# Issuing the copies of block 0's q rows from two engines, SyncE and ScalarE

### Which function is being tuned?

```python
x = x + 0.5 * ffn(layernorm(x))        # FFT, complex product, inverse FFT: one real matrix, plus bias
h = layernorm(x)                       # the second layer norm
latent = h @ Wc_down
q = (latent @ Wq_up).reshape(B, T, 16, 8)
kv = latent @ Wkv_up                   # one key and one value head of 8 for all 16 heads
att = softmax(causal(q @ k.T / sqrt(8)))
x = x + (att @ v).reshape(B, T, 128) @ Wc_proj
x = x + 0.5 * ffn(layernorm(x))
# x is (4, 1024, 128) float32
```

### What was edited?

SyncE issues block 0's copies for the first head pair (half 0) only. Those for the second head pair are issued by ScalarE, right behind its cast of the first part, each when its part is there. SyncE still issues all eight copies of block 1, now ordered by half.

```diff
+Q_LOADS = (0, 0, 2), (0, 5, 1), (1, 2, 2), (2, 4, 1)
 
         @block.sync
-            def load_q(c):
-                for a, term, copies in ((0, 0, 2), (0, 5, 1), (1, 2, 2), (2, 4, 1)):
-                    assert set(Q_TERMS[term:term + copies]) == {a}
+            def load_q(c, half):
+                for a, term, copies in Q_LOADS:
                     sp.wait_ge(q_made[a], c + 1)
-                    for f in range(PAIRS):
-                        row, of = HALF * f + HD * term, HALF * f
-                        sp.dma_start(q_sb[row:row + copies * HD, c, :, :, :].rearrange("r g i t -> r g (i t)"),
-                                     q_parts[c][of:of + copies * HD * GROUPS, a, :]).then_inc(q_loaded[c], 16)
+                    row, of = HALF * half + HD * term, HALF * half
+                    sp.dma_start(q_sb[row:row + copies * HD, c, :, :, :].rearrange("r g i t -> r g (i t)"),
+                                 q_parts[c][of:of + copies * HD * GROUPS, a, :]).then_inc(q_loaded[c], 16)
...
-            for c in range(BLOCKS):
-                load_q(c)
+            load_q(0, 0)
+            for half in range(PAIRS):
+                load_q(1, half)
...
         @block.scalar
+            def load_q_half():
+                for a, term, copies in Q_LOADS:
+                    act.wait_ge(q_made[a], 1)
+                    nc.scalar.dma_start(q_sb[HALF + HD * term:HALF + HD * (term + copies), 0, :, :, :]
+                                        .rearrange("r g i t -> r g (i t)"),
+                                        q_parts[0][HALF:HALF + copies * HD * GROUPS, a, :]).then_inc(q_loaded[0], 16)
...
                 elif name == "q":
                     act.wait_ge(full[name, key], 1)
                     bank = s1_bank[0] if key == 0 else misc[:, :]
                     copy(q_parts[key][:, 0, :], bank).then_inc(q_made[0], 1)
+                    if key == 0:
+                        load_q_half()
```

### What does the profiler show before the change?

How to read it: one execution, slowest core, us unless ns; L and a number is a source line. 1 busy time by engine, 2 the same in 40 slices (tenths; PEclk the granted TensorE clock), 3 DMA queues, 4 the chain that set the end, 5 groups by cost and what they waited for, 6 DMA issues and landing times.

```text
span 111.2 us, 2568 instructions; the slowest of 8 cores (107.0 to 111.2 us)
## 1 busy us (share of the span) xinstructions
PE 93.0 (84%) x1014; PEld 54.2 (49%) x1014; DVE 73.6 (66%) x161; ACT 54.5 (49%) x129; POOL 14.9 (13%) x51
## 2 busy tenths in 40 slices
PE   6746789892891899999996999899998999997950
PEld 6634769791470445454542344343453253355940
DVE  0058797395059678859999987999997442614531
ACT  2213324434500203538752877677767998990110
POOL 5008380033003101100010011001001001000200
PEclk9995556999755555569999999999999999999999
DMA  0960000012010200000000000000000000001001
GB/s 16 236 211 0 0 0 0 6 50 67 27 57 14 71 7 1 1 0 7 3 0 1 6 0 1 3 7 0 0 7 0 0 1 6 0 1 46 6 0 50
DMA packets 2140, 2.53 MB, mean 23 GB/s; under 512 B 464, under 2 KB 1744, under 8 KB 2128
## 3 DMA queue, kind: packets, MB, share of 16 engines
q1 hardware_dynamic: 1696, 1.61, 4.9%
q10 hardware_dynamic: 432, 0.76, 2.5%
HBM read 1.29 MB, written 0.26 MB: 14 GB/s over the span
## 4 chain that ended last, share of the span: by engine, by line
PE 59%; DVE 12%; DMA 9%; ACT 8%; SPq 5%; issue 5%; ACTq 0%; DVEq 0%
PE o_ps L694 16%; PE st L673 10%; PE s1p L651 9%; DMA x_sb<-in_x 5%; ACT probs L810 5%; PE st L520 5%; SPq L487 4%; DVE z L874 2%; PE misc L603 2%; PE s1p L656 2%; PE s1p L673 2%; DMA q_sb<-q_parts 2%; PE st L676 2%; DVE mx_late L979 2%; PE o_ps L615 2%
## 5 line engine op out<-in xcount | busy, mean ns | idle before, releaser
L810 ACT ACTIVATE probs<-st 128x512 f32<-128x512 f32 (+1 forms) x66 | 33.7, 551 | 16.7 <-PE st L676 12.4
L979 DVE TENSOR_REDUCE mx<-s1p 128x2 f32<-128x1024 f32 (+3 forms) x32 | 31.1, 1018 | 9.7 <-PE s1p L656 7.9
L694 PE MATMUL o_ps<-probs,v_sb 128*32 128x256 f32 (+3 forms) x384 | 24.2, 346 | 0.1
L673 PE MATMUL st<-q_sb,k_sb 50*128 50x512 bf16 (+3 forms) x80 | 21.2, 342 | 1.7 <-DMA q_sb<-mT 0.8
L651 PE MATMUL s1p<-k_sb,q_sb 48*128 48x512 bf16 (+3 forms) x96 | 21.1, 377 | 0.4 <-DMA q_sb<-q_parts 0.3
L694 PEld LDWEIGHTS o_ps<-probs,v_sb 128*32 128x32 f32 x384 | 8.9, 111 | 9.3 <-issue 5.8
L520 PE MATMUL st<-ones 128*128 128x128 bf16 x118 | 12.1, 280 | 1.0 <-DVE ones L992 1.0
L673 PEld LDWEIGHTS st<-q_sb,k_sb 50*128 50x128 bf16 x80 | 6.6, 97 | 12.2 <-ACT probs L810 8.5
L979 DVE TENSOR_REDUCE mx_late<-s1p 128x2 f32<-128x1024 f32 (+3 forms) x16 | 12.1, 809 | 0.1
L520 PEld LDWEIGHTS st<-ones 128*128 128x128 bf16 x118 | 10.1, 128 | 3.0 <-issue 1.8
L656 PE MATMUL s1p<-hide,eyes 64*128 64x128 bf16 x64 | 10.2, 252 | 0.0
(11 more groups left out here) (123 smaller groups left out, 96.0 us busy)
## 6 DMA issues: line engine op xcount, KB each, us to landing
x_sb<-in_x SPq DMA_DIRECT2D x2, 256.0 KB, 6.4
q_sb<-q_parts SPq DMA_DIRECT2D x8, 64.0 KB
first_sb<-in_first ACTq DMA_DIRECT2D x1, 320.0 KB, 6.1
q_sb<-q_parts SPq DMA_DIRECT2D x8, 32.0 KB
q_sb<-mT SPq DMA_DIRECT2D x16, 2.0 KB
out<-out_sb SPq DMA_DIRECT2D x2, 128.0 KB, 1.8
second_sb<-in_second ACTq DMA_DIRECT2D x1, 232.0 KB, 7.1
third_sb<-in_third ACTq DMA_DIRECT2D x1, 192.0 KB, 7.0
```

The costliest lines, as they stand in the source:

```text
L673: done = mm(st_bank[bank][:, off:off + P * (BSTEPS - first)], k_sb[rows, P * j:P * (j + 1)], q_sb[rows, c, g, first:, :].rearrange("r i t ...
L694: last = mm(o_ps[32 * h:32 * h + 32, QT * first:BLK_OWN], v_sb[:, j, :], pr, start=(e == 0 and n == 0), stop=(e == len(S2[c]) - 1 and n == ...
L810: nc.scalar.activation(probs[:, s % PROBS, f, 0:width], st_bank[item[2]][:, 0:width], ACT.Exp, scale=SCALE).then_inc(exp_done, 1)
L979: last = v.tensor_reduce(dst[:, :, i % BSTEPS], s1p[n % 2][:, :].rearrange("p (f w) -> p f w", f=PAIRS)[:, :, off:off + width], axis=AX.X, ...
```

### What were the times without the change?

| what | value |
|---|---|
| median of 3 runs | 113.03 us (113.01 to 113.26) |
| the profiled execution's own time | 113.2 us |
| its span on the slowest core (core 1) | 111.2 us |
| spans of the eight cores | 107.0 to 111.2 us |
| mean granted TensorE clock, core 1 | 0.860 |
| TensorE matmuls busy | 93.0 us (84%) |
| VectorE / ScalarE / GpSimd busy | 73.6 / 54.5 / 14.9 us |

### What was expected?

The prediction took block 1's chain through ScalarE's Ln to q to bound the first scores, with one dense chain behind: 113.03 + 2.5 = 115.5, plus 0.1 for the clock, gave 115.6 us, range 114.2 to 116.9.

### Did it help?

Slower: a run takes 2.7% more time than it did.

The changed kernel took 115.9 us (median of 4 runs, 115.64 to 117.69) against 113.15 us for the kernel before in the same comparison; the ratio is 1.0266, with a 95% interval of 1.0149 to 1.0384, so it is slower. The forecast was 115.6 us, range 114.2 to 116.9.

What follows compares the result with a forecast made beforehand.

Steps and rivals of the forecast that it cites:

- nearly nothing to gain: Block 0's first scores: block 1's q matmuls stand ahead until 29.86 us, so even free copies gain only about 0.2 us.
- as the prediction had reckoned: Block 0's q copies: the last would land near 28.3 us instead of 30.07 us.
- the loss comes through ScalarE's order: ScalarE executes in order, so its issues delay block 1's Ln; the scores start 2.4 to 2.6 us late.
- the wait for the third part of q, plus one issue: ScalarE before block 1's Ln: waits until 25.22 us, issues for 0.69 us; Ln near 25.9 us, 2.6 us later.
- the last one of the sum: From first scores to kernel end: the delay carried through, 113.03 + 2.5 = 115.5, plus 0.1 us for the clock.
- one dense chain: Work behind block 0's first scores: mostly one dense chain, so the 2.5 us delay is carried to the end.
- 0.1 us as an estimate: TensorE's longer pause: 0.1 us added for a clock that may fall earlier.
- the clock's term: The forecast's addition for TensorE's clock falling earlier during the longer pause: 0.1 us.
- The way to the other side that was named: TensorE's low stretch ending some 5 us earlier relative to the work returns 2.5 us: 113.0 us; faster overall had 0.04.

### Why was the prediction right, and where its sum was not?

The main cause of the measured loss is that ScalarE, which works in order, issues four copies ahead of the Ln of block 1's second layer norm, and that TensorE meanwhile pauses long enough to lose its clock. The issues take 3.25 to 3.6 us; the Ln starts 3.5 us behind the q cast (ScalarE's cast of the first part of block 0's q) instead of 0.66; TensorE's pause ahead of z2T, the transposes of block 1's normalised rows, grows from 1.87 to 4.18 us; and the first scores start 10.4 us behind the cast instead of 7.4 (medians over the cores). Moving the four issues behind the Ln took the ratio from 1.0266 to 1.0069. Leaving them there and filling the pause with 64 more keep-busy matmuls took it to 0.9973 (0.9915 to 1.0031). The late Ln makes the pause, and the clock is how the pause costs; a smaller part is the lateness itself.

How the clock costs can be read behind the q cast. It fell to half rate there at 6.2 us in the kernel before and at 6.3 us in the changed one (medians over the cores; 5.3 to 11.4 and 4.9 to 7.5): by the median it fell no earlier. But z2T and q of block 1, which started at 4.3 and 5.7 us, now start at 6.6 and 8.4 us, behind the fall. With 64 more keep-busy matmuls in the pause the clock fell at 11.9 to 13.8 us, behind both.

Point by point:

- That there was nearly nothing to gain was right for the slowest core. The prediction said that block 1's q matmuls arrive 0.2 us before the last copy of block 0, and the scores of that core did wait 0.25 us for it. Over the cores this wait was nothing on three and 0.2 to 1.2 us on five, longest where the clock was still full during q. After the change the copies landed 5.4 to 5.6 us behind the q cast instead of 7.4, as the prediction had reckoned (5.6), and the first scores follow the q matmuls with no wait for a copy.
- That the loss comes through ScalarE's order was right. A kernel in which ScalarE issues nothing and only waits at that place took 1.0147 times the time of before, and one that only reorders block 1's copies 0.9967.
- When the Ln starts was said to be set by the wait for the third part of q, plus one issue: 2.6 us later than before. It came 2.8 us later, and for another reason: on seven of eight cores ScalarE did not wait, since the part was there, 2.0 to 2.5 us behind the q cast, before the third issue had ended, and on the other core it waited 0.05 us. What filled the time was the second issue, which took 1.11 to 1.50 us where 0.69 was reckoned.
- The step that failed is the last one of the sum. The prediction carried the lateness to the end one to one, "2.5", since the work behind is "one dense chain", and allowed "0.1 us as an estimate" for a clock that may fall earlier. With the clock kept up, the same late Ln put the first scores only 1.5 us late (8.93 against 7.44), and the kernel was level with the one before. So the clock's term was most of the loss, not 0.1 us: 1.5 us by the first scores, where z2T took 1.09 us instead of 0.63 and q 2.05 instead of 1.10, and the rest in a longer low stretch behind them (23.9 us instead of 13.7, medians over the cores). The late Ln by itself cost the slowest core at most 0.3%, by the interval. In the mean span of the eight cores it is not nothing: with the pause filled in both, the kernel with the late Ln was 1.1 us longer than the one with the Ln on time, and filling the pause took 2.3 of the changed kernel's 2.9 us.
- That the total came out near the measured one is in good part luck: the lateness was carried with too much, the clock with too little, and the two errors nearly cancel. The terms do not simply add: in the kernel before, a pause of 4.1 us with the Ln on time costs 1.3 us, an Ln 1.9 us late with a pause of 3.3 us costs 1.7 us, and an Ln 2.8 us late with a pause of 4.2 us, as in the changed kernel, 3.0 us (1.0266).
- The way to the other side that was named, a clock that recovers earlier relative to the work, did not happen by itself: the low stretch ended 30.1 us behind the q cast instead of 26.8 (medians). With 64 more keep-busy matmuls it ended at 27.1 us, 3 us earlier than in the changed kernel and nearly as in the kernel before, at nearly the time given for it, 113.0 us; but most of the gain came from the other end, as the stretch also began 6.7 us later, which the prediction did not consider.

The Trainium skill, "TensorE: Matmul & The Clock Gate", Part 1, says that the throttled level is the default and activity releases it. The traces agree as far as that goes: the clock fell to half rate in or behind a pause of 3 to 4 us on every core, within 2 us behind one of 1.87 us on five of eight, and where the pause was 0.5 us it was still full 5 us after it.

The Trainium skill, "DMA: Bandwidth & Descriptors", section on issuing engines not being separate DMA queues, says that issuing from several engines saves only the issuing time, usually small beside the DMA. Here it was not small: one issue took 0.6 to 1.5 us beside 2.40 us from the start of the last issue to the landing of its copy in the kernel before, and it was time that the second engine did not have.

What stays open: why two issues alone, with the Ln only 1.5 us late, cost the slowest core about as much as four (ratio 1.0226, 1.0142 to 1.0309), though in the mean span they cost about half (1.6 us of 2.9); how the loss divides among later steps of the kernel, since the low clock changes the order in which TensorE's work meets ScalarE and VectorE; and whether the change gains anything with the four issues behind the Ln and the pause filled as well, since with a full clock the kernel before waited 0.6 us for the last copy. No run here has both.

### What carries over to other kernels?

Before a DMA issue is moved to a second engine, look at what that engine does next in its own order and who waits for it: the issues' time is taken from that chain, here up to 3.6 us to save 0.2 us on the slowest core. Price a delay ahead of TensorE as a pause with a clock, too, not only as lateness: look at whether the idle time grows to where the trace shows the clock fall, or pushes work behind that fall, and what the matmuls behind it take at either level. If the delay can't be avoided, fill the pause; if an issue must go to a busy engine, put it behind that engine's last step that someone waits for.

### What did the runs show of the hardware?

- An issue of one of these copies took 0.57 to 0.80 us on SyncE. On ScalarE the first, third and fourth took 0.60 to 0.78 us, but the second 1.10 to 1.51 us on every core of every kernel in which ScalarE issues, also where the Ln came first or SyncE was held back. SyncE issued this same copy in 0.71 us in the kernel before. Within each kernel the second issue was longer on all the even cores than on any odd one, as 1.33 to 1.50 us against 1.11 to 1.26 in the changed kernel. The reason for either is not known.
- The low clock outlasts the pause by far. In the changed kernel TensorE counted as busy 6.00 of 6.00 us between 42 and 48 us, at 0.50 granted; the low stretch was 13.7 to 27.3 us long, and 13.7 to 23.9 us in the kernel before, whose pause was 1.87 us.
- The Ln was 2.8 us late, but z2T only 2.3 us (6.60 against 4.28 us behind the q cast). Part of GpSimd's Newton step ran faster later, on every core: the same operation took 0.67 us while VectorE made the third part of q, and 0.23 us alone. The timeline of the kernel before, core 1:

```profile
24.53 0.69 DVE L942 TENSOR_TENSOR q_parts<-q_rest,q_parts 128x512 bf16<-128x512 f32 x1
24.63 0.67 POOL L1041 TENSOR_SCALAR newton<-newton 128x4 f32<-128x4 f32 x1
```

and of the changed kernel, core 2:

```profile
26.67 0.23 POOL L1051 TENSOR_SCALAR newton<-newton 128x4 f32<-128x4 f32 x1
```
